# Last feed-forward products taken token tile by token tile, and constant matmuls in TensorE's waits ahead of the expert layer

**Profiler page.** One profiled execution on the slowest core, in us unless ns is written; L12 is line 12 of the kernel. 1 busy time (PEld: TensorE's weight loads), 2 busy tenths in 40 slices (PEclk: granted clock), 3 DMA queues, 4 the chain that ended last, 5 costly groups with the idle time before them and its releaser, 6 DMA issues.

```text
span 618.5 us, 10390 instructions
## 1 busy us (share of the span) xinstructions
PE 588.9 (95%) x2977; PEld 284.3 (46%) x2978; DVE 450.2 (73%) x1075; ACT 399.6 (65%) x1107; POOL 278.1 (45%) x218
## 2 busy tenths in 40 slices
PE   8999999999998899999799999989999999996896
PEld 7545444444443444443254455534545444444342
DVE  4898885666676788887799999969997365457422
ACT  4878244555564487878999999969997255353100
POOL 0390014244430245555988888858886000002532
PEclk9999999999999999999999999989999999998799
DMA  7921102444411179886999999999999675631301
GB/s 253 422 114 68 69 1 94 162 159 179 170 34 69 34 157 224 181 219 127 170 182 194 185 193 172 209 200 178 189 175 190 193 265 203 229 112 69 109 28 69
DMA packets 180557, 96.68 MB, mean 156 GB/s; under 512 B 170528, under 2 KB 170656, under 8 KB 176672
## 3 DMA queue, kind: packets, MB, share of 16 engines
q1 hardware_dynamic: 178976, 91.95, 61.9%
q0 software_dynamic: 960, 3.15, 1.6%
q10 hardware_dynamic: 576, 1.05, 0.4%
HBM read 52.08 MB, written 2.10 MB: 88 GB/s over the span
## 4 chain that ended last, share of the span: by engine, by line
PE 72%; DVE 14%; ACT 6%; DMA 3%; issue 3%; POOL 1%; SPq 0%; ACTq 0%; DVEq 0%
PE bank L1322 67%; DVE arena L1173 2%; DMA arena<-arena 2%; PE bank L1541 2%; ACT bank L554 2%; PE bank L1646 1%; DMA arena<-in_stream 1%; ACT arena L756 1%; DVE ln_st L832 1%; DVE arena L860 1%; DVE arena L838 1%; POOL arena L490 1%; ACT arena L751 1%; DVE arena L980 1%; DVE arena L868 1%
## 5 line engine op out<-in xcount | busy, mean ns | idle before, releaser
L1322 PE MATMUL bank<-arena 128*128 128x512 f16 (+1 forms) x2448 | 542.2, 380 | 13.8 <-DMA arena<-arena 4.4
L1322 PEld LDWEIGHTS bank<-arena 128*128 128x128 f16 (+1 forms) x2448 | 237.7, 98 | 296.3 <-issue 12.7
L490 POOL TENSOR_TENSOR arena<-arena 128x512 f16<-128x512 f32 x128 | 149.9, 1171 | 33.7 <-ACT arena L751 28.4
L1173 DVE CUSTOM_DVE_ANT_0 arena<-bank,arena 128x512 f32<-128x512 f32 x128 | 87.8, 686 | 14.9 <-PE bank L1322 9.7
L756 ACT ACTIVATE arena<-arena,lift 128x512 f32<-128x512 f32 x128 | 91.4, 714 | 5.2 <-DVE lift L1176 3.8
L828 DVE SCALAR_TENSOR_TENSOR arena<-arena 128x512 f16<-128x512 f32 (+1 forms) x100 | 70.1, 751 | 29.0 <-ACT arena L534 28.8
L751 ACT ACTIVATE arena<-arena 128x512 f16<-128x512 f32 x128 | 78.8, 616 | 1.6 <-DMA arena<-arena 1.6
L534 ACT ACTIVATE arena<-arena 128x512 f16<-128x512 f32 (+1 forms) x100 | 55.8, 616 | 33.8 <-PE bank L1322 19.0
L480 POOL TENSOR_TENSOR arena<-arena 128x512 f16<-128x512 f32 x32 | 45.1, 1408 | 66.7 <-DVE arena L1092 66.7
L554 ACT ACTIVATE bank<-bank 128x128 f32<-128x128 f32 x192 | 50.5, 263 | 25.6 <-PE bank L1322 21.6
L503 POOL TENSOR_TENSOR arena<-arena 128x512 f16<-128x512 f32 x4 | 4.6, 1160 | 92.5 <-ACT arena L797 87.4
(11 more groups left out here) (145 smaller groups left out, 477.7 us busy)
## 6 DMA issues: line engine op xcount, KB each, us to landing
arena<-in_stream SPq DMA_DIRECT2D x28, 1024.0 KB, 4.9
arena<-in_ffn_scale SPq DMA_DIRECT2D x11, 768.0 KB, 5.0
arena<-in_ffn_int SPq DMA_DIRECT2D x11, 512.0 KB, 3.5
arena<-arena SPq DMA_TRANSPOSE x160, 3.4
arena<-in_nat SPq DMA_DIRECT2D x2, 1024.0 KB, 9.9
arena<-in_stream ACTq DMA_DIRECT2D x4, 256.0 KB, 6.0
arena<-in_stream SPq DMA_DIRECT2D x4, 256.0 KB, 5.7
arena<-in_x SPq DMA_DIRECT2D x1, 1024.0 KB, 8.6
```

Of the source, the lines that this page charges most:

```text
L490: nc.gpsimd.tensor_tensor(p_nat[u][:, S2:2 * S2], xn[:, (u + 2) % 4, :], p_nat[u][:, 0:S2], ALU.subtract).then_inc(p_lo, 1)
L1173: nc.vector.tensor_tensor_reduce(xn[:, (u + 2) % 4, :], bank[u % 4][:], mask[:, u % 2, :], -1.0, BIG, ALU.add, ALU.min, nmax[:, u % 4, 0:1 ...
L1322: mm = nc.tensor.matmul(out_ap, w, m, start=start and n == 0, stop=stop and n == 3 * len(pairs) - 1, skip_group_check=True)
```

**Starting point.**

| | before |
|---|---|
| time, median of three | 621.21 us |
| the profiled execution's own time | 620.28 us |
| its span | 618.5 us |
| TensorE busy | 588.9 us, 95% of the span |
| VectorE busy | 450.2 us, 73% |
| ScalarE busy | 399.6 us, 65% |
| GpSimd busy | 278.1 us, 45% |
| mean granted TensorE clock | 0.987 |
| TensorE's share of the chain that ended last | 72% |

**Reference program.**

```python
def ffn(x):                       # hidden = 1376, padded to 11 tiles of 128
    a = x @ W1.T; b = x @ W3.T    # W1, W3, W2 dequantized from 4-bit words and scales
    return (silu(a) * b) @ W2.T

def experts(x):                   # 8 experts, each 512 x 512; a token takes one
    selected = argmax(softmax(x @ gate_w.T + gate_b))
    for j in range(8):
        yj = x @ expert_w[j].T + expert_b[j]
        out = out + where(selected == j, yj, 0.0)

x = x + quantized_product(layernorm(x), ctx)
x = x + ffn(layernorm(x))
x = x + attention(layernorm(x), ctx)      # 32 heads of 128, q and k normalized
x = x + experts(layernorm(x))
```

**Modification.** The last two hidden tiles of the feed-forward part are multiplied by W2 token tile by token tile, after both are ready, with a third buffer for h and W2 of the last tile; `ffn_ab` of the last tile comes ahead of the product of the tile two before it. The norm of two query units is put behind the transposition of the last token tile. In the expert part TensorE runs matmuls of constants (ones by ones, 128 columns, 78 of them in four places) into an unused bank; the permutation is made from an f16 table; the copies of names and starts are moved, one copy of the one-hot table is dropped; and the first expert step uses another bank and multiplies the high parts of the tokens first, then the low parts as they come.

```diff
--- before.py
+++ after.py
@@ -48,6 +48,7 @@
 CROSS_BANKS = [6, 7, 2, 3]
 K_BANKS = [0, 1, 4, 5]
 V_BANKS = [[0, 1, 4, 5], [0, 1, 2, 3]]
+FIRST_BANK = 4
 TURN_BANKS = {1: [6, 7, 4, 5], 2: [4, 5, 6, 7], 3: [4, 5, 6, 7]}
 
 START_PIECES = [[], [], [(2, [0, 1, 2, 3])], [], [(3, [0, 1])], [(3, [2])], [(3, [3])], []]
@@ -121,10 +122,11 @@
         w2_f = [at(166 + 2 * s, 512, F32) for s in range(2)]
         w13_hi = [at(170 + 4 * s, 1024, F16) for s in range(2)]
         w13_lo = [at(172 + 4 * s, 1024, F16) for s in range(2)]
-        w2_hi = [at(178 + 2 * s, 512, F16) for s in range(2)]
-        w2_lo = [at(179 + 2 * s, 512, F16) for s in range(2)]
-        h_hi = [at(182 + 2 * s, 512, F16) for s in range(2)]
-        h_lo = [at(183 + 2 * s, 512, F16) for s in range(2)]
+
+        w2_hi = [at(kib, 512, F16) for kib in (178, 180, 118)]
+        w2_lo = [at(kib, 512, F16) for kib in (179, 181, 119)]
+        h_hi = [at(182 + 2 * s, 512, F16) for s in range(3)]
+        h_lo = [at(183 + 2 * s, 512, F16) for s in range(3)]
 
         q_all = at(124, 2 * G * REP * S, F16)
         q_nat = [at(112 + 2 * s, 2 * D, F16) for s in range(4)]
@@ -147,6 +149,7 @@
         bias_s = at(164, T * D, F32)
         perm = at(188, T * 512, F16).rearrange("p (t n) -> p t n", t=T)
         before = at(197, P, BF16)
+        iota_h = at(192, 512, F16)
         names = at(163, T * 2, F16).rearrange("p (t k) -> p t k", t=T)
         row_of = at(198, T, I32)
         expert_of = at(199, T, I32)
@@ -645,8 +648,11 @@
 
             def w2_hi_part(j, par):
                 act.wait_ge(w2_scaled, j + 1)
-                wait(act, ffn_tile, j - 1)
-                nc.scalar.activation(w2_hi[par], w2_f[par], ACT.Copy, scale=W_SCALE).then_inc(w2_cut_hi, 1)
+                last = isinstance(j, int) and j == HT - 1
+                if not last:
+                    wait(act, ffn_tile, j - 1)
+                nc.scalar.activation(w2_hi[2 if last else par], w2_f[par], ACT.Copy, scale=W_SCALE).then_inc(
+                    w2_cut_hi, 1)
 
             def weights_in(j, par):
 
@@ -685,8 +691,10 @@
                 wait(act, h_ready, j - 1)
                 nc.scalar.activation(xn[:, par, :], bank[2 * par][:], ACT.Silu, scale=1.0 / W_SCALE).then_inc(silu_a, 1)
                 act.wait_ge(h_ready, j + 1)
-                wait(act, ffn_tile, j - 1)
-                nc.scalar.activation(h_hi[par], xn[:, 2 + par, :], ACT.Copy).then_inc(h_cut_hi, 1)
+                last = isinstance(j, int) and j == HT - 1
+                if not last:
+                    wait(act, ffn_tile, j - 1)
+                nc.scalar.activation(h_hi[2 if last else par], xn[:, 2 + par, :], ACT.Copy).then_inc(h_cut_hi, 1)
                 weights_cut(j, par)
 
             ffn_step(0, 0)
@@ -720,10 +728,9 @@
             for t in range(T):
                 layer_norm_std(2, t, t + 1)
                 if t == T - 1:
-
-                    for n in range(2):
-                        q_square_of(0, n)
+                    q_square_of(0, 0)
                 turned_x(2, [t])
+            q_square_of(0, 1)
             q_group(0, 0)
             q_group(1, 1)
             with act.Fori(1, 3) as m:
@@ -1031,7 +1038,8 @@
 
             def w2_lo_part(j, par):
                 dve.wait_ge(w2_cut_hi, j + 1)
-                nc.vector.scalar_tensor_tensor(w2_lo[par], w2_f[par], W_SCALE, w2_hi[par], ALU.mult,
+                slot = 2 if isinstance(j, int) and j == HT - 1 else par
+                nc.vector.scalar_tensor_tensor(w2_lo[slot], w2_f[par], W_SCALE, w2_hi[slot], ALU.mult,
                                                ALU.subtract).then_inc(w2_cut_lo, 1)
 
             def weights_in(j, par):
@@ -1070,7 +1078,8 @@
                 nc.vector.scalar_tensor_tensor(xn[:, 2 + par, :], xn[:, par, :], 1.0 / W_SCALE,
                                                bank[2 * par + 1][:], ALU.mult, ALU.mult).then_inc(h_ready, 1)
                 dve.wait_ge(h_cut_hi, j + 1)
-                nc.vector.tensor_tensor(h_lo[par], xn[:, 2 + par, :], h_hi[par], ALU.subtract).then_inc(h_cut_lo, 1)
+                slot = 2 if isinstance(j, int) and j == HT - 1 else par
+                nc.vector.tensor_tensor(h_lo[slot], xn[:, 2 + par, :], h_hi[slot], ALU.subtract).then_inc(h_cut_lo, 1)
                 weights_cut(j, par)
 
             ffn_step(0, 0)
@@ -1103,12 +1112,12 @@
                         then(nc.vector.scalar_tensor_tensor(x_res[:, t, :], banks[t][:], scale, x_res[:, t, :],
                                                             ALU.mult, ALU.add))
                         layer_norm_stats(t)
+                    if t >= lag and not early:
+                        turned_x(stage, [t - lag])
                     if stage == 2 and t == T:
 
                         for n in range(2):
                             q_norm(0, n)
-                    if t >= lag and not early:
-                        turned_x(stage, [t - lag])
                     if t < T:
                         layer_norm_out(stage, t)
 
@@ -1225,6 +1234,7 @@
 
             dve.wait_ge(sort_loaded, 16)
             nc.vector.tensor_copy(before, sort_c[:, SC_BEFORE:SC_BEFORE + P])
+            nc.vector.tensor_copy(iota_h, sort_c[:, SC_IOTA:SC_IOTA + 512])
             residual(3, o_out, bank[0:4], 1.0 / (W_SCALE * O_SCALE))
 
 
@@ -1245,22 +1255,22 @@
             then(nc.vector.tensor_reduce(first[:], cand[:], AX.X, ALU.min))
 
             chosen_of = over(first[:].unsqueeze(2), te)
-            then(nc.vector.tensor_tensor(onehot[:], over(index.unsqueeze(1), te), chosen_of, ALU.is_equal))
-            nc.vector.tensor_copy(choice_b, onehot[:])
+            nc.vector.tensor_tensor(choice_b, over(index.unsqueeze(1), te), chosen_of, ALU.is_equal)
             nc.vector.tensor_tensor(below, over(iota[:, 0:EXPERTS + 1].unsqueeze(1), [P, T, EXPERTS + 1]),
                                     over(first[:].unsqueeze(2), [P, T, EXPERTS + 1]), ALU.is_gt).then_inc(chosen, 1)
+            nc.vector.tensor_copy(names[:, :, 0], sort_c[:, SC_PLACE:SC_PLACE + T])
+            nc.vector.tensor_copy(names[:, :, 1], first[:]).then_inc(named, 1)
 
 
             dve.wait_ge(counted, 1)
             counts = bank[1][:, 0:T * EXPERTS].rearrange("p (t e) -> p t e", t=T)
-            then(nc.vector.tensor_tensor(cand[:], onehot[:], counts, ALU.mult))
-            nc.vector.tensor_copy(starts, bank[1][:, T * EXPERTS:T * EXPERTS + EXPERTS + 1])
+            dve.wait_ge(chosen, 1)
+            then(nc.vector.tensor_tensor(cand[:], choice_b, counts, ALU.mult))
             then(nc.vector.tensor_reduce(place, cand[:], AX.X, ALU.add))
-            nc.vector.tensor_copy(names[:, :, 0], sort_c[:, SC_PLACE:SC_PLACE + T])
-            nc.vector.tensor_copy(names[:, :, 1], first[:]).then_inc(named, 1)
             for t in range(T):
-                nc.vector.tensor_scalar(perm[:, t, :], iota, place[:, t:t + 1], None, ALU.is_equal).then_inc(
+                nc.vector.tensor_scalar(perm[:, t, :], iota_h, place[:, t:t + 1], None, ALU.is_equal).then_inc(
                     perm_ready, 1)
+            then(nc.vector.tensor_copy(starts, bank[1][:, T * EXPERTS:T * EXPERTS + EXPERTS + 1]))
             dve.wait_ge(indexed, 1)
             of = bank[3][:, 0:2 * T].rearrange("p (t k) -> p t k", t=T)
             nc.vector.tensor_copy(row_of, of[:, :, 0]).then_inc(index_ready, 1)
@@ -1308,7 +1318,7 @@
                 dve.wait_ge(ys_ready, min(n + 1, T))
                 dve.wait_ge(e_unit, n + 1)
                 wait(dve, e_added, n)
-                nc.vector.scalar_tensor_tensor(rows, bank[n % 4][:], step_mask[:, n:n + 1], rows, ALU.mult,
+                nc.vector.scalar_tensor_tensor(rows, bank[FIRST_BANK if n == 0 else n % 4][:], step_mask[:, n:n + 1], rows, ALU.mult,
                                                ALU.add).then_inc(e_added, 1)
 
 
@@ -1455,17 +1465,17 @@
                                  (xT_hi[:, c, :], xT_lo[:, c, :])) for c in range(C)])
                 mm.then_inc(ab_done, 1)
 
-            def ffn_down(j, par, start=False, stop=False):
+            def down_part(j, slot, t, start=False, stop=False):
+                tok = slice(t * P, (t + 1) * P)
+                return three(bank[4 + t][:], [((h_hi[slot][:, tok], h_lo[slot][:, tok]), (w2_hi[slot], w2_lo[slot]))],
+                             start=start, stop=stop)
+
+            def ffn_down(j, par, start=False):
                 pe.wait_ge(h_cut_lo, j + 1)
                 pe.wait_ge(w2_cut_lo, j + 1)
                 for t in range(T):
-                    tok = slice(t * P, (t + 1) * P)
-                    mm = three(bank[4 + t][:], [((h_hi[par][:, tok], h_lo[par][:, tok]), (w2_hi[par], w2_lo[par]))],
-                               start=start, stop=stop)
-                    if stop:
-                        mm.then_inc(ffn_out, 1)
-                if not stop:
-                    mm.then_inc(ffn_tile, 1)
+                    mm = down_part(j, par, t, start=start)
```

(53 more changed lines are left out.)

**Forecast.** TensorE was taken as the bound, busy 95% of the span. Feed-forward end 3.0 us plus tail 3.8 us gave 6.8 us off 621.2, so 614.4 us, 80% range 612.3 to 617.2.

**After the run.** New time over old: 0.9889, so faster.

The changed kernel took 615.12 us (median of 4 executions, 613.85 to 615.54) beside 621.13 us for the kernel before (620.51 to 624.28): a ratio of 0.9889, 95% interval 0.9866 to 0.9911, so 6.0 us less. The forecast was 614.4 us. The profiled execution took 614.98 us, with a span of 613.2 us instead of 618.5.

The account below looks back on a forecast made before the run.

Parts of the forecast that it names:

- The tail: Expert part's sort and first expert products: steadier clock, covered wait and shorter VectorE work together save 3.8 us.
- the feed-forward end: Waits before the new layer norm's transposition, first query product and last token tile's second half shrink, together saving 3.0 us.
- The clock: Tail's sort: constant products fill the 2.23 and 1.33 us waits, the clock stays up, and 2.2 us go.
- the 1.86 us of the first four sort products: Tail: cited as evidence that sort products run partly at half clock, with a granted clock of 0.60.
- The shorter work of VectorE before the sort: Tail: fewer VectorE operations and a faster table save about 0.7 us of the 1.33 us wait.
- The wait of 0.87 us before the first expert products: Tail, before the experts: the 0.87 us wait is covered by the high products.
- Finishing the last two hidden tiles token tile by token tile: Feed-forward end: first bank comes 2.0 to 2.6 us earlier, a gain of about 1.9 us on the first two waits.
- The 0.7 us that were to remain of the waits: Feed-forward end: what is left of the 0.90 and 1.51 us waits before the transposition and first query product.
- Putting the norm of two query units behind the last transposed tile: Feed-forward end: about 1.1 of the 1.23 us wait before the last token tile's second half goes.
- four banks gave room: Expert sums: their gathers start with the index, less early than the products, but four banks give room; no size given.
- The way to the other side: Constants at half speed delay the chain 1.5 us, hidden-tile cuts stall TensorE: about 621.5 us; within 0.5% had chance 0.06.

**Why the prediction was right, and where it was wrong.**

**The main cause of the gain** lies in two places. The tail is 3.7 us shorter (52.3 to 48.6 us from the last layer norm's first transposition to the end of the last expert product, the same in two executions). The end of the feed-forward part is up to 3.1 us shorter. Both are places where TensorE stood still or ran at half clock, and TensorE is almost always busy between them, so what it gained reached the end: 621.13 to 615.12 us, forecast 614.4.

That the median came so near the forecast is partly luck. In the first profiled execution 2 us of the forecast gain were missing at the feed-forward end. Taken once more, the changed kernel took 613.38 us beside 622.46 for the kernel before on the same chip, a gain of 9.1 us where 6.8 were forecast. The profiled execution of the kernel before (620.28 us) is one of its fastest, and on that chip its mean granted clock was 0.982 to 0.987 against 0.996 to 0.998 for the changed kernel. Where its slower executions lost more, no trace here shows.

**The tail: forecast 3.8 us, measured 3.7.** Two parts of like size add up. With the constant products alone left out the tail took 50.5 us, so they are worth 1.9 us on top of the rest. With everything else of the tail undone (the f16 table, the moved and dropped copies, the first expert step's order) and the constants kept it took 50.6 us, so that is worth 2.0. Against the 52.3 us with neither, the constants alone bring 1.7 us and the rest alone 1.8.

- The clock: forecast 2.2 us, all in the sort of the tokens; measured 1.9, of which 1.4 in the sort and 0.5 in the small products ahead of it, which the forecast left out. With the f16 table as well, the sort got 2.0 us shorter (9.6 to 7.6). Before, TensorE waited 2.23 us for the last token tile, had small products and further waits of 0.83 and 1.72 us, and the granted clock was 0.50 (1.2 GHz) from about 569 us into the sort. With the constants in these waits it is 1.00 (2.4 GHz) throughout, and without them it fell again, to 0.50 behind the same wait of 2.23 us. The Trainium skill's TensorE: Matmul & The Clock Gate, Part 1, has the same two levels and calls the low one the default that activity lifts; by that, products of constants count as work like any other, and the trace agrees (clock 1.00 with them, 0.50 without).
- The step that was mis-sized: the 1.86 us of the first four sort products was read as half clock alone. At full clock, with the permutation still made from the f32 table, they took 1.56 us, and 1.16 us with the f16 table; at half clock they took 1.86 us with either table. So the clock alone brings 0.3 us there and the table alone nothing; together they bring 0.7. At full clock VectorE sets the pace: it makes a permutation tile every 0.40 us from f32 and every 0.26 us from f16 (four in 1.67 and 1.14 us, one 0.48 and 0.35 us long). These 0.4 us are most of why the other edits brought 2.0 us where 0.87 + 0.7 were forecast. The Trainium skill's VectorE: DVE Perf Modes, section The perf-mode tier table, gives 1227 ns for a scalar operation on 2048 f32 elements and 693 ns on bf16; an estimate from these for 512 elements is a difference of 0.13 us each. This case's rows, with f16, show 0.13 (0.48 against 0.35 us).
- The shorter work of VectorE before the sort: forecast 0.7 us, measured 0.56. With these edits undone the sort starts 13.06 us behind the last layer norm's first transposition, instead of 12.50.
- The wait of 0.87 us before the first expert products went as forecast: the products that need only the high parts of the tokens run while VectorE copies the low ones. With that order undone it was back, at 0.87 us.

**The feed-forward end: forecast 3.0 us, got 1.0 in the first profiled execution and 3.1 in the second.** The step that failed for the first is that the whole gain would reach the query products each time. The forecast took what sets the stage to be the waits at its end; it did not look at whether h itself would be on time.

- Finishing the last two hidden tiles token tile by token tile was forecast at 1.9 us and is worth 2.0 when h is on time: the first query product starts at 199.53 to 199.71 us in four executions with the new order, and at 201.7 us in both with the old one. The 0.7 us that were to remain of the waits measured 0.81.
- In the first profiled execution it started at 201.81 us. There the weight scales landed late three times within 34 us (waits of 0.37, 0.34 and 0.87 us on VectorE, and the unpacking behind them took 1.91, 1.94 and 1.81 us instead of 0.87), h came late, and TensorE waited 0.20, 1.15 and 0.40 us for it ahead of the stage. A single delay of this size was absorbed elsewhere: the kernel before had one (a wait of 0.46 us, then 1.90 us of unpacking), and so had the kernel without the constants (0.47, then 1.90), and TensorE ran on through both loops without a wait. In a second profiled execution of the same program there was one late load, far from the end, and the first query product started at 199.71 us; it took 613.03 us, with a span of 611.2 instead of 613.2. That the late scales cost the first one its 2 us is read from its trace; loading the packed words earlier left no wait for scales but changed nothing (613.31 against 613.38 us), as there was nothing to win on that chip. How many of the other executions behind the 615.12 us were hit can't be told from their times alone.
- Putting the norm of two query units behind the last transposed tile was forecast at 1.1 us. Put back, the 1.23 us wait is there again, and 1.0 us of it is left at the start of the attention.

**Nothing was given back.** The expert layer's sums wait for gathers that start with the index; as forecast, four banks gave room: the 120 products behind the first step take 26.06 us with no wait in between. The way to the other side, in which the constants run at half speed and delay the chain, did not come up: TensorE still waited 0.43 us after the longest group of them.

**What to carry to other kernels.**

Where TensorE must wait a microsecond or two several times in a row for small work of other engines, look at the granted clock of the products behind: products of constants into an unused bank cost nothing as long as their sum stays below the wait (32 of 128 columns took 1.95 us here, in 2.4), and were worth 1.9 us. When the last step of a long sum is late, finishing the last two steps output tile by output tile brings the first output forward without taking a product away. And before a gain is read from one trace, check that the stage ahead was on time in it: a loop fed through two buffers can pass a late transfer on to its end.

**What the runs showed of the hardware that was not expected.**

- In the old order of the feed-forward end the clock fell behind three waits that sum to 2.62 us with 12 full products between them, in one execution and not in the other: six query products took 2.72 us in one and 1.46 us in the other, with the same waits ahead. So the same waits may cost 1.6 us more (3.35 against 1.73 us to the next tile's products), or nothing.
- The length of a wait does not decide alone. In the attention, ahead of the same six products, the clock fell behind waits of 2.31, 3.03 and 3.15 us, and stayed at 1.00 behind 2.10, 2.21, 2.25, 2.46 and 2.66 us. Without the constants it was 0.50 right behind the tail's wait of 2.23 us (four transposing products in 1.11 us); in the kernel before, the same four products behind the same wait still took 0.66 us, and the clock fell about a microsecond later.
- Two executions of one program differed by 2.0 us of span through the loads of the scales. A wait of a few tenths of a microsecond on them cost over a microsecond where GpSimd's operation on 128x512 f32 had begun before the second unpacking: one unpacking then took 1.4 to 1.55 us instead of 0.47 (six rows in four executions; in a seventh, where half of GpSimd's operation was over, 0.82). Where GpSimd began later, the two unpackings took 0.88 us together in spite of a late load, and GpSimd's operation took 1.36 to 1.57 us instead of 1.26. So the two engines seem to hold each other up; no experiment here tested it.
